# When a ring's places are given back, and which stage multiplies a bias

### What does this kernel compute?

```
# layers 1 and 2, each edge and each node's own loop
h = x @ W;  e = leaky_relu(al_s[src] + al_d[dst])
out = segment_sum(softmax_over_dst(e) * h[src], dst) + b
# stage 3
m1 = (node_h @ W_node + b_node)[src] * (dist @ W_dist + b_dist)
m2 = edge_h @ W_edge + b_edge
m  = tanh(concat([m1, m2]) @ W_comb)
h  = segment_sum(m, dst);  out = x + h / norm(h)
```

### What does the change do?

The ring's places are given back by a list: for the first 32 pairs of each layer GpSimd loads the pair's last step from `release` and waits for that; from pair 32 on it waits as before. The landing semaphores count pairs instead of tiles (16 of them, reports 12 pairs behind). The bias leaves `combine` and becomes a bf16 product of 256 columns into the attribute products of each tile in layers 1 and 2.

```
-LANDING = 32
-BEHIND = 24
+LANDING = 16
+BEHIND = 12
+EXACT = 32
...
+    k.release = k.sb("release", [1, EXACT], I32)
...
-    def report(self, pool, t):
-
-        pool.wait_ge(self.landing[t % LANDING], 16 * (t // LANDING + 1))
-        pool.sem_inc(self.landed, 1)
+    def report(self, pool, q):
+
+        pool.wait_ge(self.landing[q % LANDING], 32 * (q // LANDING + 1))
+        pool.sem_inc(self.landed, 2)
...
-        if t >= BEHIND:
-            self.report(pool, t - BEHIND)
+        if t % 2 == 0 and t // 2 >= BEHIND:
+            self.report(pool, t // 2 - BEHIND)
...
-                                ).then_inc(self.landing[t % LANDING], 16)
+                                ).then_inc(self.landing[t // 2 % LANDING], 16)
...
+        sp.wait_ge(after_ready, 1)
+        sp.dma_start(k.release[:, :].rearrange("a (p n) -> a p n", n=2), after_i[0:EXACT // 2, :]
+                     ).then_inc(k.release_in, 16)
...
         link(dve.tensor_tensor(key_f, key_i, pair_i, ALU.add))
+        dve.tensor_scalar(after_i, key_f, 1.0, None, ALU.add).then_inc(after_ready, 1)
...
-        pe.matmul(self.ps_p[j % 2][:, 0:D], ea_t, k.w_edge_comb[:, :], start=True, stop=True)
+        pe.matmul(self.ps_p[j % 2][:, 0:D], k.ones3[:, :], k.bias3[:, :], start=True, stop=False)
+        pe.matmul(self.ps_p[j % 2][:, 0:D], ea_t, k.w_edge_comb[:, :], start=False, stop=True)
...
-                pool.wait_ge(summed, t // 2 - RING + NT)
+                p = t // 2 - RING
+                if p < EXACT:
+                    last_step = pool.value_load(k.release[0:1, p:p + 1], min_val=1, max_val=STEPS)
+                    pool.wait_ge(summed, last_step)
+                else:
+                    pool.wait_ge(summed, p + NT)
...
             def combine(v, s):
+                pe.wait_ge(turned_out, v + 1)
                 at_least(pe, z_ready, v - 1)
-
-                pe.matmul(ps_z[s % 2], k.ones3[:, :], bcast(k.bias3[:, :], [[0, 2], [1, D]]), start=True, stop=False)
-                pe.wait_ge(turned_out, v + 1)
                 for n in range(2):
                     last = pe.matmul(ps_z[s % 2][:, n * D:(n + 1) * D], gated_t[:, s % 2, n, :], k.w_comb1[:, :],
-                                     start=False, stop=n == 1)
+                                     start=True, stop=True)
```

More of the change, by code:

```diff
@@ L293, in prepare_edges @@
     key_i = room.take(KEY_ROWS, [KEYS // 2], I32)
+    after_i = room.take(KEY_ROWS, [KEYS // 2], I32)
     key_f = room.take(KEY_ROWS, [KEYS // 2])
@@ L330, in prepare_edges @@
     dst_in = k.sem("dst_in")
+    after_ready = k.sem("after_ready")
+    k.release_in = k.sem("release_in")
     consts = k.sem("consts")
@@ L1604, in _ @@
             if t >= 2 * RING and t % 2 == 0:
-                pool.wait_ge(summed, t // 2 - RING + NT)
+                p = t // 2 - RING
[4 more added lines that the diff above has]
+                    pool.wait_ge(summed, p + NT)
             rows.gather(k, pool, table_dram, t)
-        for t in range(TILES - BEHIND, TILES):
-            rows.report(pool, t)
+        for q in range(PAIRS - BEHIND, PAIRS):
+            rows.report(pool, q)
     @block.tensor
@@ L1744, in _ @@
                 pool.wait_ge(k.start_ready, 1)
+                pool.wait_ge(k.release_in, 16)
                 pool.wait_ge(k.zero_out, 64)
```

### Where does the old version spend its time?

The page is one execution under the profiler, slowest core; times in us unless marked ns, Lnnn a source line. Parts: engine busy times, 40 slices in busy tenths (PEclk is TensorE's granted clock), DMA queues, the critical chain, the costliest instruction groups (busy, mean ns, idle before and its releaser), DMA issues. The chain is left out here.

```text
span 1524.3 us, 30684 instructions
## 1 busy us (share of the span) xinstructions
PE 1251.6 (82%) x7578; PEld 978.0 (64%) x7579; DVE 946.8 (62%) x2304; ACT 504.8 (33%) x1114; POOL 1041.1 (68%) x1087
## 2 busy tenths in 40 slices
PE   3693479998888787768899989985799999999995
PEld 2493367776666565746777777754566666766674
DVE  8798466765555575376444444567566666666666
ACT  2592234333333203023333333303333333333332
POOL 5477774777777735776577777760577777777755
PEclk9786699999999998679999999997799999999998
DMA  7535587887777623469788888842476677767742
GB/s 225 177 94 144 131 244 204 254 243 221 230 221 221 199 59 71 103 173 275 215 243 240 244 244 242 247 133 91 122 202 207 208 207 207 205 202 207 207 137 68
DMA packets 242861, 288.29 MB, mean 189 GB/s; under 512 B 77322, under 2 KB 216183, under 8 KB 242047
## 3 DMA queue, kind: packets, MB, share of 16 engines
q1 hardware_dynamic: 186873, 176.99, 37.8%
q0 software_dynamic: 43008, 105.58, 26.5%
q10 hardware_dynamic: 12906, 4.81, 1.5%
HBM read 212.98 MB, written 74.63 MB: 189 GB/s over the span
## 5 line engine op out<-in xcount | busy, mean ns | idle before, releaser
L1634 PE MATMUL bank<-ring,work 128*128 x1408 | 388.9, 403 | 64.3 <-issue 43.6
L1881 POOL DMA_INDIRECT ring<-node_dram,tile_src x314 | 298.7, 951 | 147.3 <-issue 89.0
L262 POOL DMA_INDIRECT ring<-atable_dram,tile_src x314 | 318.5, 1014 | 111.8 <-issue 91.4
L262 POOL DMA_INDIRECT ring<-btable_dram,tile_src x314 | 301.0, 958 | 109.3 <-issue 88.4
L1634 PEld LDWEIGHTS bank<-ring,work 128*128 128x128 f32 x1408 | 244.3, 192 | 139.7 <-issue 114.8
L1651 DVE TENSOR_TENSOR nodes<-bank,nodes 128x260 f32 (+1 forms) x352 | 149.4, 424 | 182.5 <-PE bank L1634 179.7
L1953 PE MATMUL bank<-ring,work 128*128 x704 | 197.0, 404 | 9.2 <-ACT ring L1899 3.8
L1992 DVE TENSOR_TENSOR work<-bank,ring 128x512 f32<-128x512 f32 x157 | 108.6, 692 | 121.6 <-PE bank L1939 121.6
L1953 PEld LDWEIGHTS bank<-ring,work 128*128 128x128 f32 x704 | 120.4, 190 | 85.6 <-issue 75.9
L1672 DVE TENSOR_TENSOR ring<-ring,step_ex (+1 forms) x157 | 113.0, 720 | 90.5 <-POOLq L256 90.5
L1939 PE MATMUL bank<-w_comb,work 128*128 128x256 f32 x628 | 163.5, 382 | 0.0
(11 more groups left out here) (259 smaller groups left out, 1813.9 us busy)
## 6 DMA issues: line engine op xcount, KB each, us to landing
ring<-parts_dram SPq DMA_DIRECT2D x157, 384.0 KB
parts_dram<-work SPq DMA_DIRECT2D x80, 384.0 KB
parts_dram<-hot SPq DMA_DIRECT2D x76, 384.0 KB, 3.4
x_nodes<-in_edge_attr_dram SPq DMA_DIRECT2D x40, 256.0 KB
hot<-in_edge_attr_dram SPq DMA_DIRECT2D x38, 256.0 KB
x_nodes<-in_edge_attr_dram SPq DMA_DIRECT2D x40, 128.0 KB
ring<-atable_dram,tile_src POOLq DMA_INDIRECT x314, 3.5
ring<-btable_dram,tile_src POOLq DMA_INDIRECT x314, 4.0
```

Source lines behind the costliest of these rows:

```text
L262: pool.indirect_dma_start(self.ring[:, t % (2 * RING), :], None, table_dram, bass.IndirectOffsetOnAxis(ap=k.tile_src[:, t:t + 1], axis=0)) ...
L1634: last = pe.matmul(ps[b], onehot[:, s % MSGS, n, :], pair[:, n * cols:(n + 1) * cols], start=n == 0, stop=n == 1)
L1881: pool.indirect_dma_start(node[:, q % HELD, n, :], None, table_dram, bass.IndirectOffsetOnAxis(ap=k.tile_src[:, t:t + 1], axis=0)).then_in ...
```

### How long did it take before?

| | us |
|---|---|
| median of 3 runs (1525.06 to 1526.38) | 1526.34 |
| the profiled execution, its span | 1526.28, 1524.3 |
| TensorE busy in the span | 1251.6 (82%) |
| GpSimd busy in the span | 1041.1 (68%) |
| first and last gather, layer 1 | 91.7, 549.1 |
| first and last gather, layer 2 | 612.3, 1024.9 |
| first and last gather, stage 3 | 1077.7, 1470.9 |
| GpSimd's long wait for a ring place, layer 1, layer 2 | 16.4, 13.7 |

### Faster or slower?

About level: a run takes 0.37% less time than it did.

The changed kernel takes 1520.23 us (median of 9 runs, 1517.77 to 1523.11) against 1526.34 us for the kernel before (9 runs beside it): a ratio of 0.9963, 95% interval 0.9951 to 0.9974. It is some 6 us faster, where 30 us were forecast. The profiled execution has a span of 1520.4 us, 3.9 us less than before.

A forecast was written before the change was run, and what follows sets the result against it. The prediction took GpSimd's gathers, 2.5 us a pair, to set mostly the end of all three stages, with TensorE needing less. Savings of 13 + 9 + 8 = 30 us gave 1496 us, range 1486 to 1513.

The forecast's parts named there:

- 13 us saved in layer 1: Layer 1: exact release values remove GpSimd's full-ring stall, the longest 16.4 us; register loads give back some 3 us.
- 9 in layer 2: Layer 2: 9 us saved by removing GpSimd's 13.7 us stall, with TensorE's idle time absorbing the bias products.
- 8 in stage 3: Stage 3: without the bias only TensorE's backlog behind the last gather goes, saving 8 us.
- 32 register loads: Layers 1 and 2, GpSimd: loads for the exact waits, priced by no row, give back some 3 us per layer.
- The 40.5 us: Layers 1 and 2: total put on GpSimd's stalls, once per layer when its ring is full.
- where the old rule returns at pair 32: Layers 1 and 2: from pair 32 the loose rule holds, but TensorE reaches step 51 just about in time.
- TensorE's busy time of 179.4 in 200 us: Layer 2, 800 to 1000 us: TensorE needs less than the gathers; the bias nearly uses up its idle time.
- The other side of the forecast: Register loads of 1 us or more, or TensorE limiting layer 2, cancel the gains: about 1531 us; slower given 0.06.
- 17 us of TensorE time per layer: Layers 1 and 2: cost of the added 256-column bf16 bias product, about half the 512-column one's 0.22 us each.
- the gathers' 2.5 us a pair: All three stages: GpSimd issues a gather every 1.25 us, two per pair, which mostly sets the end.
- TensorE's 34 us: Stage 3: TensorE loses 0.22 us in each of 157 steps, 34 us of work, most of which becomes idle.
- The forecast's tail of some 7 us: End of stage 3: gather, gate, turn and product after the last gather starts, some 7 us, leaving 8 us saved.

### Why was the prediction wrong?

**The main cause.** The change gained 13.3 us in layer 1, where GpSimd's stall for a ring place was real (9.7 us with the ring part alone), lost 8.5 us of it in layer 2, where TensorE and not GpSimd set the pace and was handed the bias products, and gained nothing in stage 3, where taking the bias off TensorE only uncovered a wait for ScalarE. The ring part alone (list and landing semaphores), with the bias left in stage 3, left layer 2's sums at 351.3 us (351.4 before); the bias part alone made them 359.8 us, the same as the whole change (359.9). The forecast was 13 us saved in layer 1, 9 in layer 2 and 8 in stage 3; layer 2 missed by 17.5 us and stage 3 by 8.9.

**Layer 1: the number came out, part of it by luck.** Forecast: 13 us saved, the stall of 16.4 us less some 3 us for 32 register loads, a price that no row gave. (The 40.5 us that it put on the stalls of both layers are the two stalls, 30.1 us, and 34 of the 0.3 us gaps that stand ahead of every gather.) Measured: 13.3 us from the first gather to the last sum (481.2 to 467.9). The stall went, and the register loads cost nothing that shows: the time ahead of a gather stayed at 0.30 us. Against that, the changed kernel's trace has a wait of 2.8 us (6.5 in layer 2) where the old rule returns at pair 32, which the forecast had put at nothing because TensorE would be there just in time. Nor are the 13.3 us the ring's alone: with the ring part alone it was 9.7 us (471.5), and with the bias alone layer 1 was 4.6 us shorter (476.6). The traces of two further kernels, the one before and the changed one with an exchange in stage 3 only, took 481.0 and 464.9 us. So under either rule of the ring layer 1 was 3.6 to 6.6 us shorter with the bias in it (three traces on either side), and the ring's own part is some 9 to 12 us. Why layer 1 is shorter with the bias in it is open.

**Layer 2: the step that failed.** The prediction held that the gathers set layer 2's end and that TensorE had idle time to take the added products; it counted 9 us saved (13.7 us of stall less 3 would be 10.7; nothing was said of the rest). TensorE's busy time of 179.4 in 200 us was read as a tenth of room. It was no room: most of that idle time comes at the change of each turn of 8 steps, in which TensorE's queue mostly waits for no one that the profile names. One such change in the kernel before, in the timeline of TensorE (L1474 turns, L1634 sums):

```profile
878.14 0.44 PE L1474 MATMUL bank<-ident,hot 128*128 128x128 f32 x2 [0.77 <-issue]
879.28 1.13 PE L1634 MATMUL bank<-ring,work 128*128 x4 [0.70 <-issue]
```

And one in the changed kernel (L1497, L1495 and L1496 are products, L1487 turns, L1653 sums):

```profile
868.91 0.39 PE L1497 MATMUL bank<-w_dist_ext,hot 65*128 65x128 f32 x2
869.99 0.43 PE L1487 MATMUL bank<-ident,hot 128*128 128x128 f32 x2 [0.70 <-issue]
871.11 1.13 PE L1653 MATMUL bank<-ring,work 128*128 x4 [0.68 <-issue]
872.07 0.27 PE L1495 MATMUL bank<-bias,ones 65*128 65x256 bf16 x1
872.19 0.59 PE L1496 MATMUL bank<-w_edge_comb,hot 128*128 128x256 f32 x2
```

Two gaps of 0.7 us, each marked "issue" and not with a releaser, and the same again one turn later, at 887.5 and 888.6. A turn takes 17.5 us there (872.07 to the answering product at 889.61). In the kernel before, the waits ahead of turns (7.7 us) and ahead of sums (7.5 us) make up 15.2 of the 20.6 us in which TensorE was idle from 800 to 1000 us. What fills these gaps was not tried. What the prediction should have read is the wait of layer 2's sums for a landed gather, in TensorE's waits of the kernel before from 640 to 1040 us:

```profile
PE bank L1474 <- issue: 11.6, 17, 1.1
PE bank L1634 <- issue: 9.3, 18, 0.7
...
PE bank L1634 <- POOLq L256: 4.0, 7, 0.7
```

4.0 us in 7 waits (L256 is GpSimd's report of a landed tile), six of them at a change of turn and no longer than the gap that stands there anyway: the sums were hardly ever short of rows. The last gather at 1024.9 us stood near the last sum at 1040.0 us by chance, not as its cause. In the changed kernel the last gather of layer 2 starts at 1003.6 us, and the last sum comes 32 us later. The other side of the forecast, about 1531 us, had named the added products as layer 2's limit, but only together with register loads of 1 us or more, and those did not come.

**The added product: the price was right, and half of it showed.** 17 us of TensorE time per layer was forecast, all of it hidden in idle time. The bias product does take 0.11 to 0.12 us from its start to the next (872.07 to 872.19), some 18 us over layer 2's 153 tiles, and layer 2 grew by 8.5 us. Between 740 and 1000 us the commonest step, counted from its first sum to that of the next, grew from 1.84 to 1.96 us, while the longer ones among the ordinary steps, of about 2.0 us, stayed as they were. Which small wait took up the product in those was not tried.

**Stage 3: right on the pace, wrong on what held TensorE back.** The prediction said that the gathers' 2.5 us a pair would keep most of TensorE's 34 us from showing, and so it was: the gathers kept 2.5 us a pair, and TensorE's 30.4 us became idle time. It also said that TensorE, 0.22 us a step lighter, would work off its distance behind the gathers, for 8 us. The distance stayed (16.0 us behind the last gather before, 17.3 after), because it was never TensorE's work that made it: a chain of sum, turn, copy and tanh through TensorE and ScalarE takes 2.44 us a step, and the 0.22 us of the bias ran in time that TensorE would have waited for ScalarE. With tanh put ahead of the copy in ScalarE's order, and nothing else, the distance fell to 7.0 us and the kernel took 1512.98 us; the kernel before with the same exchange fell to 7.3 us and 1520.40 us. The distance was there to be won, and it was the order of two instructions that won it; with the exchange in both kernels, stage 3 is 1.2 us shorter without the bias (404.0 to 402.8 us). The forecast's tail of some 7 us was about right; that a lighter TensorE would bring the stage down to it was not. The Trainium skill's page "PSUM — Partial Sum Buffer" (Engine vs sequencer instructions) says that the queues of ScalarE, VectorE and GpSimd are strictly first in, first out; the trace agrees, as a tanh whose input was ready stood behind a copy whose input was not (in the changed kernel VectorE had finished a tanh's input at 1299.18 us, the turn that the copy waits for began at 1299.64, the copy at 1300.06 and the tanh at 1300.34).

**The bad reading behind both.** Shares of busy time were taken for room. The Trainium skill's page "Perfetto Trace Analysis" (Identifying the Most-Contended Engine) says that TensorE's matmul busy share is not a good measure of how close it is to its roofline. Here it was no measure of what sets the pace either: at 90% in layer 2 TensorE set it, and at 96% in stage 3 it did not. Part of those 96% was waiting: with the exchange alone a step of the kernel before fell from 2.43 to 2.17 us with the same products.

### What carries over to other kernels?

Before work is moved from one engine's stage to another's "idle" time, look for whose wait ends last there, and how often: an engine whose consumer waits 4.0 us for it in a whole layer is not the limit, however regular its queue looks. Where the step time of two engines agrees to a hundredth, look for a chain that goes through both: follow one step around from an instruction to the same instruction a step later, and if it closes, change the order in a queue first and the amount of work after. And a gap marked "issue" that comes back each loop turn is part of the engine's pace, not room for more.

### What was not expected of the hardware?

- A register load and a wait against its value, 32 times a layer, cost GpSimd nothing that the trace shows: where no place was waited for, the gap ahead of a gather was 0.30 us with them and without.
- A step of stage 3 lost its 512-column product (0.22 us) and kept its 2.44 us to within a hundredth, with a wait of 0.23 us in its place.
- Layer 1 was 3.6 to 6.6 us shorter with the bias products in it, by the old rule of the ring and by the list alike, and GpSimd's gathers were busy for 314.7 to 318.4 us in it instead of 318.5 to 324.0. With three traces on either side the size is uncertain, and the cause is open.
